# A long convolution with group norm: the first steps put in another order on ScalarE, TensorE, GpSimd and VectorE

### What is the reference?

```
x = x + conv(gn(x), D, A_re0, A_im0, C_re0, C_im0, log_dt0, A_re1, ..., log_dt1)

gn(v): 32 groups of 4 channels; (g - mean) / sqrt(var + 1e-5)
ssm_kernel: dtA = exp(log_dt) * A;  K = C * (exp(dtA) - 1) / A
            k[c, h, l] = 2 * real(sum_n K[c,h,n] * exp(dtA[h,n] * l)),  l = 0..255, c = 2 directions
conv(u):  k1, k2 = the kernels of the two axes, forward and backward, padded to 512
          y = irfft2(rfft2(u) * fft(k1) (x) rfft(k2))[:256, :256] + u * D
```

### Which lines change?

It moves pieces and adds or removes none.

- ACT: `split(2)` goes ahead of `group_mean(1)`, `unit_squares(2)` and the mean of unit 3. In step 0 `variance(1)` goes ahead of `z_hi(1)`.
- PE: in step 0 `dev_sum(1)` goes from ahead of `second_product(0)` to behind it.
- POOL: `newton(1)` goes from the beginning of step 1 into step 0, behind `low(3)` and ahead of `residual(3)`.
- DVE: `z_lo(0)` goes between the whole turns and the fractions of part 1.
- Tables: the third piece of part 1's moduli (ACT) goes from step 3 to step 4. Part 2's whole turns (DVE) go from steps 7, 7, 8 to steps 4, 5, 6 and its fractions from steps 7, 8, 9 to steps 5, 6, 8.

```diff
 SECOND = {"ang": (), "whole": (), "frac": (), "sine": (0, 0, 0), "expo": (1, 1, 2),
-          "mod": (2, 3, 3), "prod": (4, 5, 5), "swap": 6, "a": (5, 6), "b": (7, 7), "sum": (8, 8),
+          "mod": (2, 3, 4), "prod": (4, 5, 5), "swap": 6, "a": (5, 6), "b": (7, 7), "sum": (8, 8),
...
-THIRD = {**LATER, "ang": (-4, -3, -3)}
+
+THIRD = {**LATER, "ang": (-4, -3, -3), "whole": (0, 1, 2), "frac": (1, 2, 4)}
...
             for j in range(PAIRS):
-                if j == 1:
-                    newton(1)
                 if j and j % 4 == 0 and j // 4 + 1 < G:
                     newton(j // 4 + 1)
                 low(j + SPLIT_LEAD)
+                if j == 0:
+                    newton(1)
                 residual(j + SPLIT_LEAD)
...
             split(1)
+            split(2)
             group_mean(1)
             unit_squares(2)
             unit_mean_of_sums(3)
-            split(2)
             z_hi(0)
...
                     split(j + SPLIT_LEAD)
+                    if j == 0:
+                        variance(1)
                     z_hi(j + 1)
-                if j == 0:
-                    variance(1)
...
                 first_product(j + 1)
+                tables(j)
+                second_product(j)
                 if j == 0:
                     dev_sum(1)
-                tables(j)
-                second_product(j)
...
             for i in range(3):
                 whole_turns(1, i)
+            z_lo(0)
             for i in range(3):
                 fractions(1, i)
-            z_lo(0)
```

### What did one profiled run look like?

The page is one execution under the profiler, slowest core; times in us unless marked ns, Lnnn a source line. Parts: engine busy times, 40 slices in busy tenths (PEclk is TensorE's granted clock), DMA queues, the critical chain, the costliest instruction groups (busy, mean ns, idle before and its releaser), DMA issues.

```text
span 737.3 us, 17626 instructions
## 1 busy us (share of the span) xinstructions
PE 715.8 (97%) x6826; PEld 630.1 (85%) x6826; DVE 596.0 (81%) x1037; ACT 529.6 (72%) x669; POOL 635.2 (86%) x779
## 2 busy tenths in 40 slices
PE   4898999999999999999999999999999999999998
PEld 3777888888888888888888888888888888888887
DVE  8985999789977798878987799777997877775545
ACT  6888779676777778766896767777777667676651
POOL 2399999999989998999989999899989987877770
PEclk9899999999999999999999999999999999999999
DMA  8574787976777876877778867778758788645343
GB/s 310 193 209 143 219 271 239 299 238 228 243 261 257 266 227 214 282 245 246 248 248 251 249 224 244 267 244 282 217 200 291 244 264 248 227 160 168 123 135 148
DMA packets 135762, 170.93 MB, mean 232 GB/s; under 512 B 3200, under 2 KB 69760, under 8 KB 135680
## 3 DMA queue, kind: packets, MB, share of 16 engines
q1 hardware_dynamic: 135680, 169.82, 70.7%
HBM read 101.39 MB, written 67.63 MB: 229 GB/s over the span
## 4 chain that ended last, share of the span: by engine, by line
PE 88%; POOL 7%; ACT 2%; issue 2%; DVE 1%; DMA 0%; POOLq 0%
PE y_ps L801 43%; PE z_ps L782 42%; POOL xl L474 2%; POOL t_sb L484 2%; PE gen_ps L852 1%; POOL ang L431 1%; ACT u_sb L563 1%; PE st_ps L762 0%; PE p_turn L829 0%; POOL g_a L431 0%; PE z_ps L801 0%; DMA a_in<-in_params 0%; POOL osc L431 0%; PE p_kturn L829 0%; ACT osc L614 0%
## 5 line engine op out<-in xcount | busy, mean ns | idle before, releaser
L782 PE MATMUL z_ps<-W,xh 128*128 128x256 f16 x2048 | 344.3, 273 | 2.5 <-POOL xl L474 1.7
L801 PE MATMUL y_ps<-W,zh 128*128 128x256 f16 x2032 | 342.9, 273 | 1.0 <-DVE t_sb L984 1.0
L474 POOL TENSOR_TENSOR xl<-u_sb,xh 128x1024 f16<-128x1024 f32 x128 | 273.6, 2138 | 35.1 <-ACT xh L656 32.2
L782 PE MATMUL z_ps<-W,xl 128*128 128x256 f16 x1024 | 278.5, 272 | 0.0
L801 PE MATMUL y_ps<-W,zl 128*128 128x256 f16 x1016 | 275.3, 271 | 0.0
L962 DVE SCALAR_TENSOR_TENSOR zl<-z_ps,zh 128x512 f16<-128x512 f32 x256 | 164.5, 684 | 129.0 <-ACT zh L664 128.8
L664 ACT ACTIVATE zh<-z_ps 128x1024 f16<-128x1024 f32 x128 | 130.8, 1022 | 129.6 <-PE z_ps L782 127.6
L782 PEld LDWEIGHTS z_ps<-W,xh 128*128 128x128 f16 x2048 | 198.8, 98 | 28.4 <-POOL xl L474 2.0
L801 PEld LDWEIGHTS y_ps<-W,zh 128*128 128x128 f16 x2032 | 194.8, 96 | 29.1 <-issue 1.0
L484 POOL TENSOR_SCALAR t_sb<-x_sb,t_coef 128x512 f32<-128x512 f32 x256 | 204.7, 809 | 0.0
L984 DVE SCALAR_TENSOR_TENSOR t_sb<-y_ps,y_bc,t_sb 128x512 f32<-128x512 f32 x254 | 177.9, 741 | 0.7 <-PE y_ps L801 0.7
(11 more groups left out here) (160 smaller groups left out, 369.5 us busy)
## 6 DMA issues: line engine op xcount, KB each, us to landing
x_sb<-in_x SPq DMA_DIRECT2D x64, 1024.0 KB, 6.1
out<-t_sb SPq DMA_DIRECT2D x63, 1024.0 KB, 5.4
W<-v_rows SPq DMA_DIRECT2D x31, 1032.0 KB, 8.3
W<-v_rows SPq DMA_DIRECT2D x8, 129.0 KB, 3.8
g_b<-osc SPq DMA_DIRECT2D x12, 64.0 KB, 4.1
v_rows<-v SPq DMA_DIRECT2D x32, 16.0 KB
out<-t_sb SPq DMA_DIRECT2D x1, 512.0 KB, 2.7
out<-t_sb SPq DMA_DIRECT2D x2, 256.0 KB, 2.3
```

The source lines that it names most:

```text
L474: pool.tensor_tensor(xl[:, n % 4], u_sb[:, n % 4], xh[:, n % 4], ALU.subtract).then_inc(xl_done, 1)
L782: ins = pe.matmul(z_ps[:, n % 2, i, L * t:L * t + L], u[:, n % 4, 2 * i + s, t, :], W[:, g % 2, row + half, s:s + L], start=n_mm == 0, sto ...
L801: ins = pe.matmul(second_out(n, i, s), z[:, n % 2, 2 * i + t, s, :], W[:, w, row + half, t:t + L], start=n_mm == 0, stop=n_mm == 5)
```

### What were the times without the change?

| | |
|---|---|
| median of 3 runs | 739.09 us (739.08 to 739.09) |
| the profiled execution | 739.07 us |
| its span in the trace | 737.30 us |
| PE busy | 715.8 us, 97% of the span |
| POOL busy | 635.2 us, 86% |
| DVE busy | 596.0 us, 81% |
| ACT busy | 529.6 us, 72% |
| chain that ended last | PE 88%, POOL 7%, ACT 2% |

### What did the forecast say?

POOL's lead at the 103 us wait was taken to set the end; its 1.77 us won at low(4), PE's lead not adding and the tables at nothing, gave 739.07 - 1.77 = 737.3 us, with a range of 736.6 to 738.1 us.

### What happened to the run time?

The kernel needs nearly the same time, 0.28% less.

The changed kernel takes 737.21 us (median of 11 runs, 737.10 to 737.44); the kernel before took 739.09 us beside it on the same chip. The ratio is 0.9972, with a 95% interval of 0.9964 to 0.9980: faster by 1.9 us, a little over a quarter of a per cent. The profiled execution took 737.10 us, with a span of 735.3 us.

A forecast was written before the change was run, and what follows sets the result against it.

The forecast's parts named there:

- The bound: From 36.8 to 104 us PE and POOL are almost equally full; POOL's lead at 103 us sets the end.
- The first stall: PE at step 0: the 1.78 us wait for the squares goes; PE is some 1.2 us ahead after giving part back.
- the new wait: PE ahead of second_product(1), near 48 us: about 0.7 us on DVE's results in place of the old 1.78 us.
- The second stall: POOL ahead of low(4): newton(1) begins at 49.36 us, the wait for xh goes, POOL is 1.77 us ahead.
- The sum: Whole kernel: POOL, the later engine at 103 us, leaves 1.77 us of gain, 739.07 to 737.30 us.
- the term that put the tables at nothing: Moved pieces of parts 1 and 2: no net cost, the middle between 1.15 us lost and 1.15 us gained.
- the first rival: Steps 4 to 8: part 2's pieces cost POOL nothing, 1.15 us more gain, 736.2 us; chance 0.12.
- one of the prediction's own signs of being wrong: POOL's residual rows between 65 and 90 us far over 1.52 us would show the forecast wrong.
- PE's two waits for `xl`: PE, 36.8 to 104 us: the waits, 1.7 us in two pieces, move forward with POOL's lead.
- More is won: PE could use more than 1.77 us if POOL gave it: 2.9 us gain, 736.2 us; chance 0.12.
- The gain was not eaten: Rival: wait on results over 0.7 us, or POOL loses up to 1.15 us more; 738.5 to 739.1 us; chance 0.18.
- The slow one: Steps 5 to 7: pieces locked out by xl delay z_lo on DVE, second_product late about 5 us; 742.3 us; chance 0.05.

The follow-up runs named there:

- pe_more: The changed kernel with 12 of the 24 matmuls of first_product(4) on PE done twice with the same result: 737.30 us, ratio 0.9977 to the kernel before.
- pool_more: The changed kernel with the second piece of part 2's angles computed twice on POOL in step 1: 738.49 us, ratio 0.9991 to the kernel before.
- newton_alone: The kernel before with only newton(1) moved ahead of residual(3) on POOL: 737.33 us, ratio 0.9976 to the kernel before.
- newton_back: The changed kernel with newton(1) put back to the beginning of step 1: 739.04 us, ratio 0.9999 to the kernel before.
- tables_back: The changed kernel with the two tables (part 1's third moduli, part 2's whole turns and fractions) as they were: 737.32 us, ratio 0.9975 to the kernel before.
- tables_alone: The kernel before with only the change's two tables: 739.01 us, ratio 1.0000 to the kernel before.
- share20: The changed kernel with the second channel's residual of pairs 4 to 23 made by ACT instead of POOL: 737.61 us, ratio 0.9981 to the kernel before.
- share8: The changed kernel with the second channel's residual of pairs 4 to 11 made by ACT instead of POOL: 737.46 us, ratio 0.9982 to the kernel before.
- pool_less: The changed kernel with part 2's second and third angle pieces moved to step 10 and their later pieces put off behind them: 737.17 us, ratio 0.9976.
- newton_pool_less: The kernel before with newton(1) moved and part 2's second and third angle pieces and their later pieces put off: 737.20 us, ratio 0.9979.

### Why was the prediction right, and where it was off?

**The bound.** That POOL sets the hand-over and PE's time beside it is free was argued from the earlier trace rows. pe_more shows the one half (1.3 us of matmuls for nothing), pool_more the other (1.06 us of POOL for 1.28).

**The first stall.** It went as worked out: ACT's `zh` at 39.65 us (39.7 foretold), `second_product(0)` at 42.15 (near 42.1), `variance(1)` at 45.19 and `zh` at 45.33 (45.5), the new wait 0.74 us (0.7). That it adds nothing to the sum is shown by newton_alone and newton_back.

**The second stall.** `newton(1)` at 49.34 us (49.36), `low(4)` at 54.28 without a wait (54.3). This is the whole gain, by newton_alone.

**The sum** was mis-sized a little: `mode_sums` came 1.98 us earlier instead of 1.77, and the medians differ by 1.88. Of the 0.21, 0.03 lies at `low(4)`; the rest, 0.18, lies between `low(4)` and the hand-over (46.88 us in the earlier trace rows, 46.70 after). With the tables of before it is 46.89 in tables_back (101.20 - 54.31) and 46.86 in newton_alone (101.18 - 54.32); with the new tables it is 46.75 in tables_alone and in newton_back. So the term that put the tables at nothing was off by some 0.1 to 0.2 us in the traces, in the direction of the first rival and far from its 1.15; the medians of tables_alone and tables_back can't tell that from nothing. About 0.1 us of it is what POOL loses less to the six pieces (1.49 us against 1.59; the prediction's 1.15 us were those of five). The nothing itself was the middle of two bounds, taken because POOL has no free time in either place; how each piece would fall was not worked out, so that it came this near is in part luck.

Two smaller things don't come out. Half of 1.15 us on either side of 737.3 is 736.7 to 737.9, not 736.6 to 738.1. And one of the prediction's own signs of being wrong did appear, a residual of 2.20 us at 79.29; it was no sign, since the kernel before had 1.98 and 2.21 us in the like places.

**The step that missed** is that PE's two waits for `xl` would just move forward: they became four, 2.9 us. What PE won at its first stall had to come back somewhere, and the prediction named only the end.

**The rivals.** More is won, because PE could use more if POOL gave it: POOL gave 0.2 us. The gain was not eaten: the new wait was 0.74 us, and POOL lost no more to the pieces than before. The slow one did not decide here: its mechanism, a shut-out piece ahead of `z_lo`, was there (3.18 us at 88.43), but after 48.47 us PE has no wait on DVE in the stretch, only on POOL. In share20, where POOL no longer bounds, the same mechanism costs 1.3 us by the traces. A price of nothing depends on the cover: by those traces the tables, worth nothing here, were in the way once the cover was gone.

**My expectations** failed where they took "POOL is the bound" for a stretch and not for a place. That a microsecond off POOL ahead of the hand-over is a microsecond of time holds only as far as the next engine: DVE's results in share8 and share20, and POOL itself behind the hand-over in pool_less.

### What carries over to other kernels?

Where two engines are nearly full in the same stretch, find the hand-over at which the later one releases the other and count only that engine's waits ahead of it; what the other saves at its own stalls it pays again at the next wait, as long as the bound does not shift. Test it with two small kernels, one more instruction on each engine: only on the bound one does it lengthen the time. Of a change with many moves, try each alone, since one of them may make the whole gain and the others may cost time as soon as the bound shifts.

### What was not expected of the hardware?

A single whole turn on DVE, of 256 columns, took 4.42 us in pool_less (168.90 to 173.32) and 1.87 us in the changed kernel. POOL ran four instructions without a gap meanwhile, and it ended just behind the last of them, an `xl` (171.03 to 173.16). The changed kernel's piece began at 171.27, during that `xl` (170.86 to 172.98), and ended just behind it. The Trainium skill (SBUF — State Buffer, section "Who interferes with whom") says that whoever issues first has the shared port pair for its whole instruction. The 1.87 us piece agrees with that. The 4.42 us one shows that a piece which comes second can stand behind several instructions of POOL in a row. The 3.18 us fraction is of that kind too: the `xl` at 88.89 that it waited out began 0.46 us after it, right behind the product at 88.21. So are the 3.21 us of the earlier trace rows, which the prediction put down to the `xl` at 85.45: they began at 85.44, during a product of POOL's (84.76 to 85.48).

PE's pause of 2.06 us in pool_less was followed by 3.5 us at a granted clock of 0.61 and 0.50, the second the lower of the two levels. newton_alone's pause of 2.1 us, for the squares, had no such sequel: its windows from 42 to 46 and from 46 to 50 us show 1.00. In newton_pool_less one execution has both: 1.00 in the same two windows around its pause of 2.1 us, and 0.66 and 0.50 from 176.5 to 180 us, behind a pause of 2.06. What tells the two apart was not tried.
